# Self keys packed by six transfers in place of twelve in a decoder layer, with half the fillers of TensorE

## The diff under test

A block's self keys go to 96 rows in another order: each of the six (place, part) pairs now takes 16 rows in one stretch, and one transfer moves it from 128 source rows. The self queries get the same order of rows and still take twelve transfers. The cross side is as before. In TensorE's string 36 letters M become 18, and the letters of all engines stand in another order, with the same steps.

```diff
-        keys_packed = {z: signal(f"keys_packed_{tag[z]}", moves[z], 16) for z in ATT}
+        keys_packed = {z: signal(f"keys_packed_{tag[z]}", 2 * PRODUCTS, 16) for z in ATT}
...
-                        for half in range(2):
-                            r = half * ROWS + place * HD
-                            to = dst[:, half, :, :] if what == QUERIES else dst
-                            if z == SELF_OUT:
-                                n = HD // 2
-                                for a in range(2):
-                                    sp.dma_start(to[r + a * n:r + (a + 1) * n, :, :],
-                                                 src[half * (P // 2):(half + 1) * (P // 2), 2 * what + a, :]
-                                                 ).then_inc(packed_sem, 16)
-                            else:
-                                sp.dma_start(to[r:r + HD, :, :], src[:, 2 * what + half, :]).then_inc(packed_sem, 16)
+                        for c in range(2):
+                            rows = src[:, 2 * what + c, :]
+                            if z == CROSS_OUT:
+                                r = c * ROWS + place * HD
+                                to = dst[:, c, :, :] if what == QUERIES else dst
+                                sp.dma_start(to[r:r + HD, :, :], rows).then_inc(packed_sem, 16)
+                                continue
+
+                            r = (2 * place + c) * HD
+                            if what == KEYS:
+                                sp.dma_start(dst[r:r + HD, :, :], rows).then_inc(packed_sem, 16)
+                                continue
+                            n = HD // 2
+                            for half in range(2):
+                                sp.dma_start(dst[r + half * n:r + (half + 1) * n, half, :, :],
+                                             rows[half * (P // 2):(half + 1) * (P // 2), :]).then_inc(packed_sem, 16)
...
     TENSOR: (
-        "MMMMMMMMMMMMIMMIMMIMMMMKIMMMIMMMMMMMMMKIMMIMMIKVUVVUUVIVVVUUKIVUUIUVUVIUVUVIUIIXVUVVXUUIVVUUVVUVUIUA"
+        "MMMMMMMMIMIMIKMIMMIMIMMMKIMIKVUVVUUIVVUUVVKIUUVUIVUVUVUIVIUIVIXUVVUXUIVVUUVVUIUVUABVUIVABABVUIAAVIBU"
...
     SYNC: (
-        "WWKIWIWWIWUKWIKZWWIIUWKWXIIIIISXTKSFDIKCIITIXSSKKDKFCIFTIXSSIDCIIFFSTKXIKSDKCFFSKITXISCKFDFTSXDSCKFF"
+        "WKWWIIWWUIWKWKIZWWIIUWKWIXKIIISIXTKFDISCIKTXSSIDICIKFFITXSIKSDCKFSIFTKXSIDICFKFITSXSIKCDFFTKXSDSCKFF"
```

More of the change, by code:

```diff
@@ L233 @@
     SYNC: (
-        "WWKIWIWWIWUKWIKZWWIIUWKWXIIIIISXTKSFDIKCIITIXSSKKDKFCIFTIXSSIDCIIFFSTKXIKSDKCFFSKITXISCKFDFTSXDSCKFF"
+        "WKWWIIWWUIWKWKIZWWIIUWKWIXKIIISIXTKFDISCIKTXSSIDICIKFFITXSIKSDCKFSIFTKXSIDICFKFITSXSIKCDFFTKXSDSCKFF"
         "XDCFFGFG"),
     POOL: (
-        "ZIKIIIZZIIIZKZZZIVVUIZIUVKVUUIIIXIIXIVUUVUVVUIIIIIIXIIIFFKFTITTTFFIFIFSSSSXFFIXFFIIFTXFTFTTFFFFFKSFS"
-        "SISIIFIFIXFFFIFXFFFFTTFFTTFFFFFSFSISSFIKIIXFFIIFXFFFFFTTFFTTFFFFFFFFSSSFSKIIFIXIFXFFIFFFTFFFFTTTFFFF"
-        "FFFSSSSFFXXFFFFKFFTFTTFTFFFFFFFFFSSSSFFXFXFFFFFFFFFFFFFFFFFFGFFFFGFFFGFGFGFGGFGGGFGFGGGGFFGFGFGG"),
+        "IKZIIIZZZIIIKZZZIUVIVZUIVKVUUIIIXIIXIVUUVUVVUIIIIIIXIIIFFKFITTTTFFFIISFSSSXFFIFFXTIIXFTFFTTFFFFFSFSS"
@@ L240 @@
+        "ISIIFKIFIXFFIXFFFFFFFTTTTFFFFFFSFSISSFIIKIXFFIFFXIFFTFFTFFTTFFFFFFFFSSSFSKIIIFIXFXFFIFFFFFFTTTFTFFFF"
+        "FFFSSSSFFXXFFFKFFFFTTTTFFFFFFFFFFSSSSFFXXFFFFFFFFFFFFFFFFFFFGFFFGFFFFGFFGGGFGFGFGGGFGGGFGFGFGFGG"),
     SCALAR: (
-        "WWWIZKWWIWIWIKKWIIWWVVUKWIUVIKVUUVIUWVUIIXWVWIXUIVUVUVUWVIIUAVBIAUBBAIBIBAABIIXAXKFFFSTFFIKFDFTTFTTF"
-        "FICTDSDFTDSFISDSCSCFFDSCCTIICFDFTXXCTFTFSFFTKFFTFKTDICSDSSDFSDDSCFICFCIDFSFFCIFFCDITFFXCFFXFTFTFFTKS"
-        "TFFFFKTFIFDCSFSTDSSDISDCFCDSICFFDCFCFFDFIFIXFTFCFFTXFFTTFFTFFSFFFTFKCDFSKSISDDSTFDSCIDDSFCFCCFFIDCFI"
@@ L244 @@
-        "FIFTFXFCFXFTFFTFFSTFFTKFFTFFCTSFSDSSSCFCCSFCFFFKCTFDFFXDFFDDXFFDTFTDTFTCFSFFFTFDFFFCKSDFTSSSDCSFDCDS"
-        "CFFDCFFCFXFFDCXFFFFFFFFFFDFFDDCFFDDFCDCCCDFFCFCFFFFFGGGFFGGFFGGFFGGFFGFGGFGGGFGGGFGGFFGGFG"),
-    VECTOR: (
[L247 to L251, removed]
+        "WWWIZKWWIKWIWIIKIWWWVUVKUWVIIKUVUVIUWVWIUIXWVUIXIVUVUVUWIVUIAVIABBUIBABIABABIIXAXKFFSTFFIKFFDFTTTFTI"
@@ new lines @@
+        "FFCTDSDFTDSFISDSCSCFFDSCCTFCIDITXFXCTTFTFSFFKTFFKFDTICSDSSDFSDDFSICFCIDCFSFFFICFDCTIFFXFFCXFFTTFFSTT"
+        "KFFFFFTIKDCFSFSTSDSIDSCDFCSCDIFFCDFFFCDIFFIXFFTCFXFTTFFTFFTFFTSFFFFKCDFSSISDKSDTFDSCDFCSDIFCCFFIDFFC"
+        "FTIIFXFFFCXTFFTFTFTFSFKFFTFFCTSDFSSSCSFCSFKCFCFFTCFDFFXDFFXDDFFDTTFTCDFTFSFFFFTDFCFFKSDFTSSSDCSFDCDC"
+        "SFFDCFFFCXFFCXDFFFFFFFFFFDFFDDCFFDDFDCCCCDFCFFCFFFFFGGGFGGFGFFFGGFFFGGGGFFGGFGGGFGGGFFGGFG"),
+    VECTOR: (
+        "IIWWWIIWWIIWIIIWKIIWKWIVUVWUIKVWIUVIUIKIVUVIWUVIUXIXVIUXIWVUXVIUVWUIIWABVIAVBIUVAIBIUBIUAXITXIBSIBAT"
+        "SXTAIBSAXFSFKTSTFKFFFDCDIDCDDFICCFCFITITFITTIITTSFSTTSDXXSXCSDFSXCDSSCFFDCKDCTIDFCDDKCCTIFFFIFIFITTF"
+        "FSIDTSIFITSXTTFDXCFXSSFCDSIXFSSFCCKDCFDKDCFCCDDIFTITFFIFISFTSFIFFSITXDTFXDSTICFTTDXFCSIFSXFSFDSCFDCD"
+        "CCFCCDDFKTKFFIFIFTITSFSIFFSDTIXTITFDTTXSFCSXFSFCFSCSXDFFCDKCDCDFCCTDDFTTFTFTFTFSFSFFSXTTXKFSFXFSCXFS"
+        "DDFCDDSSCDFCDCFCDDCCFFTKTKFFTFFSFSFFSXXFXDCFCXDFFDCFCDDFCDDDFCCCFFFFDFDFFCFFCDCGFGFGGGGFFGFGFGGFGGGF"
@@ L259 @@
-        "FTXFSFCFXFFTFFTCSFFTFFSFFTKCDTCDFFCFDCFTDFFCKTSFSTDSFTSTSCTFCTSCFFSCFSSFCFFTFDFFCXDSFDFFXSDFFFDTFDTS"
-        "FDTCFTDFDFCFDSFCFDFCTDCFFCFDFFCFKTDSFTSKSFDSTCSDFSCDFFCSFDCSDFCFFFXCDFFXCFFFCFFFDFFFDCDFFFDDCFFFCDFF"
-        "CFFCDDFFDDFDCFCCDCDFCFFFCDCFCFFFFFGFFGGGFFFGFGGGGFFFGFFFGGGFGGGFFGGGFFGGGFGGGFGGFGFGGGFFGG"),
+        "MMMMMMMMIMIMIKMIMMIMIMMMKIMIKVUVVUUIVVUUVVKIUUVUIVUVUVUIVIUIVIXUVVUXUIVVUUVVUIUVUABVUIVABABVUIAAVIBU"
+        "BAIBABUBIATBITBSABIASXABTSXASTKFKFFSFTCDFIDFDCFDIDFTCFTFCTFTFIFTCDFSTDFTDSFIDSTFSITCFSTFCSTDTSCDISCT"
@@ new lines @@
+        "FCFDCSTXFFSTXSCFDTFSTCFSFFKCDTDFCTFDFFCDKDCTIFCSSDISDFSTDIFFDSCFSTCIDCTFDCSIFFFFDITSFSTFCTFFCDXFFFCS"
+        "XFSFFTSCTFFTFSKTFCFFDCKDFFDCIFDFCTFFCDFSTISTDSFSTCIDSDFSCIDSCFFFCSDTIDFCFFTSDITFFFCDFXTFFCTSFFXFTSFT"
+        "FFTCFFFTSFDFFTSDFCDFCFDCFFCFKTCFSDKFSISDTSDIDFSCIDTSFCDSFFCDSCTIFCFTFISDTFITFFDTCFSXFFCFXSFFFFTFSTCF"
+        "TFFTFFFSKCDTCDFFCDFFCDTFFCKTSDFSTSFTSTSCTFSCTFCSFFCSSFCFFTFDFXDFCFFFXSDFFDFSDTFDTSFTCDFTFDDFFCDSFCFD"
+        "FCTCFDFCFDFFFCKTDSFTSKSFSTCDSDFSCDFFSCFDCSDFCFFFXCFFXCFDFFCFFFDFFFDCDFFFCDFDFFCDFFCFFCDDFFDDFDCFDCCC"
@@ L262 @@
+        "DFCFFFCDCFCFFFFFGFFGGGFFFGFGGGGGFFFFFFGGGFFGGGFGGGFFGGGGGGFFGGGFFGGGFGFG"),
 }
```

## The computation

```python
q = apply_rope(split(x @ W_q));  lat = layernorm(x @ W_dkv) * ln_gamma + ln_beta
k = apply_rope(split(lat @ W_uk));  v = split(lat @ W_uv)
attn = softmax(where(causal, q @ k.T / 4, -inf));  x = x + merge(attn @ v) @ W_o
q, k, v = split(n(x) @ w1.T + b1), split(ctx @ w2.T + b2), split(ctx @ w3.T + b3)
x = x + merge(softmax(q @ k.T / 4) @ v) @ w4.T + b4
shared = (silu(n(x) @ shared_gate) * (n(x) @ shared_up)) @ shared_down
expert_out[e] = (silu(n(x) @ gate[e]) * (n(x) @ up[e])) @ down[e]
x = x + sum_e coef[e] * expert_out[e] + shared     # coef: the two highest router probabilities
```

## Where the time went without the edit

| | before |
|---|---|
| median of three runs | 487.78 us |
| the profiled execution | 485.64 us |
| its span on the slowest core | 483.9 us |
| TensorE matmul busy | 430.7 us (89%) |
| VectorE busy | 358.3 us (74%) |
| ScalarE busy | 228.4 us (47%) |
| GpSimd busy | 231.7 us (48%) |
| chain that ended last | PE 38%, DVE 23%, issues of the sync engine (SPq) 11%, POOL 8%, DMA 8% |

### Profiler output for the unedited kernel

One profiled execution on the slowest core, in us unless ns is written; L12 is line 12 of the kernel. 1 busy time (PEld: TensorE's weight loads), 2 busy tenths in 40 slices (PEclk: granted clock), 3 DMA queues, 4 the chain that ended last, 5 costly groups with the idle time before them and its releaser, 6 DMA issues.

```text
span 483.9 us, 13250 instructions; the slowest of 8 cores (476.8 to 483.9 us)
## 1 busy us (share of the span) xinstructions
PE 430.7 (89%) x5154; PEld 365.2 (75%) x5154; DVE 358.3 (74%) x979; ACT 228.4 (47%) x521; POOL 231.7 (48%) x308
## 2 busy tenths in 40 slices
PE   7866767978899988999999999999899999879995
PEld 7755656866678867888788878887788778647884
DVE  3755798979868698978897779778858686576433
ACT  3434536542375537444754375444553653442432
POOL 3774735431274634445735563564254424402665
PEclk9999798989899999999999999999999999998999
DMA  7537444121322331222132220522120121002201
GB/s 202 133 112 188 124 111 126 53 66 51 115 68 59 82 91 37 89 55 70 41 132 68 64 69 8 162 55 67 65 75 8 58 89 35 3 23 89 89 1 45
DMA packets 43850, 37.23 MB, mean 77 GB/s; under 512 B 5644, under 2 KB 40844, under 8 KB 42764
## 3 DMA queue, kind: packets, MB, share of 16 engines
q1 hardware_dynamic: 43788, 36.38, 25.6%
HBM read 21.38 MB, written 2.16 MB: 49 GB/s over the span
## 4 chain that ended last, share of the span: by engine, by line
PE 38%; DVE 23%; SPq 11%; POOL 8%; DMA 8%; issue 7%; ACT 4%; POOLq 0%; DVEq 0%; ACTq 0%
PE gate_up_bank L1238 10%; SPq L638 8%; PE down_bank L1238 6%; PE setup_bank L1238 5%; PE score_bank L1421 5%; DVE top_score L1137 4%; PE out_bank L1450 3%; DMA x_halves<-in_wide 2%; PE score_bank L1238 2%; DVE gated L1204 2%; POOL hidden_c L798 2%; SPq L642 2%; PE out_bank L1289 1%; DMA coef_rows<-coef_scratch_ffn 1%; POOL hidden_lo L803 1%
## 5 line engine op out<-in xcount | busy, mean ns | idle before, releaser
L803 POOL TENSOR_TENSOR hidden_lo<-hidden_c,hidden_hi 128x256 f16<-128x256 f32 x70 | 46.9, 670 | 87.9 <-ACT hidden_hi L945 87.1
L1238 PE MATMUL gate_up_bank<-xT_hi_ffn,wide_hi 128*128 128x256 f16 x280 | 77.5, 277 | 0.0
L1238 PE MATMUL gate_up_bank<-xT_lo_ffn,wide_hi 128*128 128x256 f16 x280 | 77.4, 276 | 0.0
L1238 PE MATMUL gate_up_bank<-xT_hi_ffn,wide_lo 128*128 128x256 f16 x280 | 77.3, 276 | 0.0
L1137 DVE TENSOR_REDUCE top_score<-score_bank 128x4 f32<-128x512 f32 x102 | 68.3, 683 | 8.2 <-PE score_bank L1421 7.4
L910 ACT ACTIVATE probs<-score_bank 128x512 f32<-128x512 f32 x102 | 59.6, 597 | 26.4 <-PE score_bank L1421 24.5
L798 POOL TENSOR_TENSOR hidden_c<-hidden,coef_rows 128x256 f32<-128x256 f32 x56 | 40.8, 728 | 53.3 <-DVE hidden L1214 53.2
L1204 DVE SCALAR_TENSOR_TENSOR gated<-tanh_sb,gate_up_bank 128x256 f32<-128x256 f32 x70 | 29.1, 415 | 30.7 <-ACT tanh_sb L931 30.5
L770 POOL TENSOR_SCALAR_AFFINE_SELECT probs<-probs 128x512 f32<-128x512 f32 x64 | 40.9, 650 | 18.8 <-ACT probs L910 18.4
L945 ACT CAST hidden_hi<-hidden_c 128x256 f16<-128x256 f32 x70 | 28.3, 404 | 42.6 <-POOL hidden_c L798 40.9
L931 ACT ACTIVATE tanh_sb<-gate_up_bank 128x256 f32<-128x256 f32 x70 | 26.7, 382 | 26.2 <-PE gate_up_bank L1238 25.9
(11 more groups left out here) (288 smaller groups left out, 1250.0 us busy)
## 6 DMA issues: line engine op xcount, KB each, us to landing
coef_rows<-coef_scratch_ffn SPq DMA_DIRECT2D x7, 1024.0 KB, 4.9
x_in<-in_x SPq DMA_DIRECT2D x8, 256.0 KB, 3.0
ctxT_in<-in_ctxT SPq DMA_DIRECT2D x16, 128.0 KB, 3.5
q_packed_selfo<-self_qk_hi SPq DMA_DIRECT2D x64, 32.0 KB
k_packed_selfo<-self_qk_hi SPq DMA_DIRECT2D x64, 32.0 KB
x_again<-in_x SPq DMA_DIRECT2D x8, 256.0 KB, 4.8
k_packed_crosso<-cross_qk_hi SPq DMA_DIRECT2D x32, 64.0 KB, 2.4
q_packed_crosso<-cross_qk_hi SPq DMA_DIRECT2D x32, 64.0 KB, 2.4
```

The lines of the kernel that those rows point to most:

```text
L803: nc.gpsimd.tensor_tensor(f.hidden_lo[:, n % 2, :], f.hidden_c[:, n % 2, :], f.hidden_hi[:, n % 2, :], ALU.subtract).then_inc(f.hidden_lo_ ...
L1238: last = mm(dst, a, b, start=(n == 1 and not opened), stop=(closes and n == 3 * len(pairs)), skip_group_check=True)
```

## A guess before measuring

It took TensorE as the bound from 100 us on, and VectorE and the sync engine's pack issues before. A ceiling of 3.9 + 3.5 = 7.4 us, about half taken back, left 4.0 us: 487.8 - 4.0 = 483.8 us, range 479.0 to 488.5.

## Measured

Run time went down by 2.3%.

| | before | after |
|---|---|---|
| median | 487.22 us (486.14 to 488.16, 4 runs) | 475.48 us (474.36 to 475.71, 4 runs) |
| ratio, 95% interval | | 0.977 (0.9743 to 0.9796) |
| span of the slowest core, profiled | 483.9 us | 472.6 us |
| chain, share of the span, issues of the sync engine | 11% | 3% |
| matmul busy | 430.7 us | 422.8 us |

The kernel is 11.7 us faster, about three times the 4 us that was forecast. All medians and ratios here are of runs in which no die ran at a visibly lower clock, so two of seven runs of the kernel before that stood beside the first four experiments, 500.76 and 525.32 us, are left out.

The account below looks back on a forecast made before the run.

Parts of the forecast that it names:

- the packs stand on the chain before 100 us, and pay there: Before 100 us: two key packs stand whole on the chain of waits, a third follows; each block's keys packed 3.9 us sooner.
- the first key pack gives its 3.9 us nearly whole: Pack from 27.4 to 34.6 us: it directly delays a weight chunk's load, so 3.9 us should come back nearly whole.
- VectorE caps the next two packs at 3.5 us: Between 60 and 100 us: the second and third packs' 7.8 us are capped by VectorE's 3.5 us of idle time.
- half of the sum is taken back: Early part: weight loads and VectorE's own early work take back about half of the 7.4 us, leaving 4.0 us.
- ceiling of 7.4 us: Before 100 us: the most the shorter packs could gain, 3.9 us from the first plus 3.5 us from the next two.
- the fillers are worth nothing by themselves: TensorE: fillers fall from 144 to 72 transposes, 19.7 us, in time it waits anyway, so removal by itself gains nothing.
- the new order of steps needs no term: Whole kernel: the forecast counted 4.0 us from the shorter packs and gave no gain for reordering the steps.
- a shorter issue list gives nothing after 100 us: From 100 us on: TensorE, busy 90.9 of the first 100 us there, is the bound, so fewer issues gain nothing.
- fewer fillers might lower the clock: Early stretches: with half the fillers the granted clock falls, and slower set-up matmuls and first attention lose some 6 us.
- the slower outcome at 490 us: Whole kernel: some 6 us lost to a lower clock against 4 us gained; slower by over 0.5% had chance 0.13.

Follow-up runs that it names:

- the first four experiments: Kernel before with new pack alone, 480.81 us, and with half the fillers too, 478.28 us; kernel after with old fillers, 478.97 us, and with old pack, 492.03 us.

## Looking back

### Why the prediction fell short

**Main cause.** The prediction said 483.8 us (479.0 to 488.5), and the kernel took 475.48 us. The gain of 11.7 us has three parts, and the forecast gave a term to the first alone. With the self keys packed by six issues of 583 ns in place of twelve of 613 ns, and nothing else changed, the kernel went from 486.99 to 480.81 us (6.2 us). With half the fillers on top it took 478.28 us (2.5 us). The new order of steps makes the rest (2.8 us). The pack is the largest part and the one that the order rests on: with the new order and half the fillers, but twelve transfers for the keys, the kernel took 492.03 us.

**That the packs stand on the chain before 100 us, and pay there: right for the old order.** With six issues for the keys of blocks 0 to 2 and twelve for those of blocks 3 to 7, in the old order, the ratio to before was 0.9877, against 0.9876 with six in all blocks. The sync engine's share of the chain fell from 11% to 3% in the kernel after.

**That the first key pack gives its 3.9 us nearly whole: wrong.** It was to come back nearly whole because the load of a weight chunk stands right behind the pack. With the new pack alone the first pack ended 3.6 us sooner (mean of eight cores), but the load behind it started only 0.6 us sooner, as on the profiled core it then waited for VectorE's split of an earlier chunk. The second pack started 1.4 us sooner.

**That VectorE caps the next two packs at 3.5 us, and that half of the sum is taken back: wrong.** With the new pack alone the third key pack started 1.4 us sooner and ended 6.2 us sooner, and the first FFN result came 4.4 us sooner, so most of the gain arose late, where the cap was to hold it down. VectorE's idle time between 60 and 100 us didn't cap it: in the mean of eight cores VectorE went from 35.5 to 36.8 busy us of these 40, and had done 1.1 us more between 24 and 60 us. So only 1.3 us of the 4.5 us that it had idle there were used. The halving was a guess with no row behind it. The prediction's own ceiling of 7.4 us was near the measured 6.2 us, but that is luck: its 3.9 us for the first pack were far too high, and its 3.5 us for the other two too low.

**That the fillers are worth nothing by themselves: wrong.** They lie in time in which TensorE waits, but each stands ahead of real work in the same in-order queue, and the work can become ready while they run. The normalised x is ready at 6.50 us in the kernel before, and its transposes begin at 8.98 us behind 48 filler transposes. With 18 groups of four fillers in place of 36 the kernel won 2.5 us beside the new pack alone; the kernel after with 36 put back lost 3.5 us. The chain of waits of the kernel before had a piece of 6.98 us of fillers at its head, which the prediction passed over.

**That the new order of steps needs no term, and that a shorter issue list gives nothing after 100 us: wrong, the second in the new order alone.** The order is worth 2.8 us on top of the new pack and half the fillers. In the means of eight cores it won 4.1 us at the last split of the expert weights (80.3 to 76.2 us), 2.1 us at the first FFN result (170.0 to 167.8) and 3.8 us at the seventh (468.5 to 464.7), so much of it is there before 100 us. TensorE is busy for 90.9 of the 100 us from 100 to 200 us, and the prediction took that for a limit; the kernel after has 92.6 us there (means of eight cores 90.8 and 92.9). What the issues are worth late depends on the order. With the keys of blocks 3 to 7 alone back to twelve issues, the kernel in the new order lost some 10 us (ratio to before 0.9978 against 0.977), and TensorE waited 7.9 us for small top transfers behind the key packs that it did not wait for before. In the old order the same edit cost nothing that the runs show. So late in the kernel the saved issues pay only in an order that uses them.

**That fewer fillers might lower the clock: it fell, but cost less than the fillers did.** The granted clock and busy times of the profiled core, first of the kernel after, then of the kernel before:

```profile
12.00:24.00 12.00, 5.96 (x43) 4.76 (x43) 7.24 (x15) 5.90 (x10) 9.84 (x8) 0.83 0.54 138
24.00:36.00 12.00, 9.50 (x75) 7.54 (x74) 9.17 (x18) 3.93 (x6) 8.11 (x7) 0.89 0.64 162
36.00:48.00 12.00, 9.48 (x124) 8.21 (x122) 9.85 (x22) 6.17 (x11) 7.57 (x10) 0.86 0.71 208
```

```profile
12.00:24.00 12.00, 10.47 (x101) 9.33 (x99) 8.49 (x22) 4.81 (x8) 8.93 (x7) 1.00 0.55 135
24.00:36.00 12.00, 8.09 (x70) 6.71 (x68) 6.81 (x11) 4.68 (x9) 8.62 (x8) 1.00 0.39 112
36.00:48.00 12.00, 7.96 (x120) 6.84 (x120) 6.73 (x15) 4.53 (x8) 5.82 (x6) 1.00 0.72 191
48.00:60.00 12.00, 9.26 (x116) 7.73 (x116) 9.23 (x20) 7.04 (x13) 8.15 (x9) 0.72 0.41 124
```

Where it was at the lower level, matmuls of 256 columns were issued 0.21 us apart in place of 0.11. The kernel before had its own low stretch later, 0.72 from 48 to 60 us. Between the new pack alone and the same with half the fillers, the granted clock from 12 to 48 us fell from 0.99 to 0.85 in the mean of eight cores, and the kernel was still 2.5 us faster. TensorE is busy for 24.9 of these 36 us in the kernel after, so slower matmuls may in part lie in time in which it would wait; how much they cost was not measured alone. No run with six transfers for the keys of all blocks took over 481.5 us, so the slower outcome at 490 us did not come about.

**What stays open.** Where the 2.8 us of the new order come from step by step was not taken apart: the strings of all five engines changed at once. The kernel after and the kernel with the old order were measured at different times, so that by the ratios to before this part is 2.7 us, give or take 1.7.

### What to carry to other kernels

When one engine issues all transfers in order, count the issues ahead of each transfer that someone waits for: here six fewer in each block were worth 6.2 us in the old order and 16.5 us in an order that leans on them. So a row layout that lets one transfer do the work of two is to be tried together with a new order of steps, and judged as a pair. Before a shorter pack is counted as a gain, look at what else the next transfer waits for: here the queue was free 3.6 us sooner at the first pack, and the load behind it started 0.6 us sooner. Place fillers by when the next real step is ready, not by whether the engine is idle there.

### What the runs showed of the hardware

A transfer issued by the sync engine costs its queue 583 ns for 64 KB from 128 rows and 613 ns for 32 KB from 64 rows: the queue's time goes by the number of issues and not by their bytes. Loads of 256 KB of x took it 0.43 to 0.57 us each. Of the time to initiate a transfer, the Trainium skill, "DMA: Bandwidth & Descriptors", section "Issuing engines are not separate DMA queues", says that it is usually small relative to the DMA itself. One key transfer bears that out, 0.58 us to issue and 2.5 us to land, but here twelve in a row hold the queue for 7.8 us, so for a train of small transfers the measurement decides and the issue is the larger part.

36 groups of fillers did not always keep the clock at its upper level. On the profiled core of the kernel before it was 1.00 up to 48 us. In the kernel after with the old fillers put back, the granted clock was 0.72 from 12 to 24 us, in the midst of them, and the next sixteen fillers took 3.36 us at the lower level. The upper level is 2.4 GHz and the lower 1.2 GHz: matmuls of 256 columns were issued 0.11 us and 0.21 us apart.
